# Attention burst: mixed heads ahead of the next scores on TensorE, and ahead of the masks on VectorE

## The chip, the cores and the metric

One core of a Trainium2 chip runs the whole program. The core has a matrix engine (TensorE, PE in the rows), a vector engine (VectorE, DVE), an activation engine (ScalarE, ACT), a general engine (GpSimd, POOL) and a queue that issues transfers (SP). Each engine works through its own list of instructions in order; semaphores tie the lists together. The metric is the device time of one execution in microseconds (us); the number given for a kernel is the median of several runs.

## The reference

One transformer block, on 8 batches of 128 tokens with 128 features: layer norm, cross attention with 16 heads of 64, a residual, a second layer norm, and a mixture of 16 experts (4 chosen for a token) beside one shared expert.

```
qh = split_heads(q @ Wq); kh = split_heads(k @ Wk); vh = split_heads(v @ Wv)
dots = einsum('bhid,bhjd->bhij', qh, kh) * SCALE
dots = where(mask, -max, dots); dots = where(causal, -max, dots)
attn = softmax(dots, axis=-1)
out = einsum('bhij,bhjd->bhid', attn, vh)          # then @ Wo + bo
x = x + attention(layernorm(x), ctx, ctx)
routed += g[:, e] * swiglu(x, w1[e], w2[e], w3[e])  # e = 0..15, g from the top 4 router logits
x = x + routed + shared
```

## The kernel before, in words

The attention runs in 32 steps. A step t is four heads of one batch; eight steps make a pair of batches (p is the pair, s the step in the pair), and the queries, keys and values of the next pair are made in between. What one step's heads go through is spread over several steps of the loop, engine by engine:

- TensorE computes the scores (L955) of steps t+4 and t+5 together in step t, for even t. VectorE adds mask and causal bias to the scores of one step, negates them and keeps each row's minimum (four instructions at L643, each with a read of its accumulator). ScalarE takes the exponentials and their sums (L458, four times two instructions).
- VectorE inverts the sums (L652), GpSimd scales the probabilities with them ("normalise", L343), TensorE turns them over (L965), and ScalarE copies them from PSUM (L479).
- TensorE multiplies them with the values ("mix", L984) for the two steps t-1 and t together, again in even steps; the first mix holds one step only. VectorE copies the mixed heads to SBUF (L628, `take_heads`), and TensorE projects them with Wo (L997) in the odd step that follows. After a batch's last projection VectorE finishes the batch (L661 to L667), which frees the bank for the next batch's first projection.

No scheduler is at work: each engine's list is written out by hand, as a function `step(t)` for each engine. In an even step TensorE's `step` turns one step's probabilities, computes the scores of two later steps, and mixes; VectorE's inverts sums, masks, and copies the mixed heads. In the odd steps between, VectorE also makes the bias of a later batch (L633) and copies keys (L618). In steps 22 to 26 VectorE has the router of the first four batches to do as well (L696 to L765), behind its masks and copies; ScalarE takes the router's exponentials (L472) in step 25, in the middle of its list.

The scores lie in two banks that a mask has to free (`masked`), the mixed heads in one bank that the copy has to free (`heads_ready`). GpSimd also splits the experts' weights into high and low parts (L353, L357) between its normalises. After step 31 the experts follow, 34 units of 512 tokens by one expert.

Of the kernel before, what the change touches and what calls it, by code (L numbers as in the profile page):

```python
# [21 lines left out]
def xattn_moe_program(nc, x, ctx_t, mask, wq, wk, wv, wo, bo, gate_t, expert_bias, experts, out_t):  # L22
# [60 lines left out]
    with ExitStack() as stack:  # L83
# [496 lines left out]
        def _(dve):  # L580
# [44 lines left out]
            def take_heads(n):  # L625
                parts = burst_parts(n)
                dve.wait_ge(heads_made, n + 1)
                nc.vector.tensor_copy(heads_t[:, n % 2, parts].rearrange("p a c t -> p (a c t)"),  # L628
                                      heads_ps[:, parts.start * 2 * T:parts.stop * 2 * T]).then_inc(heads_ready, 1)
# [28 lines left out]
            def finish_batch(b, bb, t):  # L658
                dve.wait_ge(mixed, t + 1)
                dve.wait_ge(xbo_ready, b // 2 + 1)  # L660
                nc.vector.tensor_tensor(y[:, b, :], mixed_ps[:, 0:D], x_bo[:, b, :], ALU.add).then_inc(mixed_free, 1)  # L661
                dve.wait_ge(mixed_free, b + 1)
                nc.vector.bn_stats(y_stats[:, bb, :], y[:, b, :]).then_inc(ln2_steps, 1)
                dve.wait_ge(ln2_steps, 2 * b + 1)
                nc.vector.bn_aggr(y_moments[:, bb, :], y_stats[:, bb, :]).then_inc(ln2_steps, 1)
                dve.wait_ge(ln2_steps, 2 * b + 2)
                nc.vector.tensor_scalar(y_var_eps[:, bb:bb + 1], y_moments[:, bb, 1:2], EPS, None, ALU.add).then_inc(ln2_var, 1)  # L667
# [123 lines left out]
            def step(t):  # L791
                p, s = t // STEPS, t % STEPS
                if t + 2 < ALL_STEPS:
                    invert_sums(t + 2, s + 2)
                if t == 0:
                    ln1_low_part(1)
                if s == 1 and p == PAIRS - 1:
                    finish_batch(2 * p - 1, 1, t - 2)
                if t + LEAD < ALL_STEPS:
                    mask_and_extreme(t + LEAD, s + LEAD, 2 * p + (s + LEAD) // GROUPS)  # L800
                if p < PAIRS - 1:
                    if s in (1, 5):
                        make_bias(2 * p + 2 + s // 4, s // 4)
                if t % 2 == 0:
                    take_heads(t // 2)
                if p < PAIRS - 1:
                    if s % 2 == 1 and s < 7:
                        take_k(s // 2, (p + 1) * UNITS + s // 2, bank[KBANK[s // 2]])
                if s == 5:
                    finish_batch(2 * p, 0, t - 2)  # L810
                if s == 1 and 0 < p < PAIRS - 1:
                    finish_batch(2 * p - 1, 1, t - 2)
                if s == 5 and p < PAIRS - 1:
                    take_k(3, (p + 1) * UNITS + 3, bank[KBANK[3]])
                if s == 7:
                    norm_batch(2 * p, 0)
                if s == 3 and p > 0:
                    norm_batch(2 * p - 1, 1)
                if t == 0:
                    dve.wait_ge(x_loaded[2], 16)  # L820
                    ln1_moments(4, B)
                if t == 2:
                    dve.wait_ge(ln1_rstd, 3)
                    ln1_norm(4, B)
                if t == 5:
                    ln1_low_part(2)
                if t == ROUTER_STEP - 1:
                    split_ln2(0)
                if t == ROUTER_STEP:
                    route_logits(0)  # L830
                if t == ROUTER_STEP + 1:
                    route_pick(0)
                if t == ROUTER_STEP + 2:
                    route_rank(0)
                if t == ROUTER_STEP + 3:
                    route_shift(0)
                if t == ROUTER_STEP + 4:
                    route_weights(0)
                    route_scale(0)
                if t == ROUTER_STEP + 7:  # L840
                    split_ln2(1)
                if t == ALL_STEPS - 2:
                    make_acts(0)
# [31 lines left out]
            for t in range(ALL_STEPS):  # L875
                step(t)
# [30 lines left out]
        def _(pe):  # L907
# [178 lines left out]
            def step(t):  # L1086
                p, s = t // STEPS, t % STEPS
                if t + 1 < ALL_STEPS:
                    turn_probs(t + 1, s + 1)
                if t % 2 == 0:  # L1090
                    if t + LEAD < ALL_STEPS:
                        for ahead in (LEAD, LEAD + 1):
                            scores(t + ahead, s + ahead, p + (s + ahead) // STEPS)
                    mix(t // 2)
                more = p < PAIRS - 1
                q_next, v_now = (p + 1) * UNITS, 4 * p
                if t == 0:
                    pe.wait_ge(ln1_low, 2)
                    pe.wait_ge(rest_split, 1)
                if s == 0 and more:  # L1100
                    pe.wait_ge(v_ready, v_now + 1)
                    make_q(0, p + 1, bank[QBANK[0]])
                if s == 1:
                    if more:
                        pe.wait_ge(v_ready, v_now + 2)
                        make_k(0, p + 1, bank[KBANK[0]])
                    if p > 0:
                        project(t - 2)
                    if more:
                        pe.wait_ge(q_ready, q_next + 1)  # L1110
                    make_v(v_now + 2)
                if s == 2 and more:
                    pe.wait_ge(k_ready, q_next + 1)
                    make_q(1, p + 1, bank[QBANK[1]])
                if s == 3:
                    if more:
                        pe.wait_ge(v_ready, v_now + 3)
                        make_k(1, p + 1, bank[KBANK[1]])
                        pe.wait_ge(q_ready, q_next + 2)
                    project(t - 2)  # L1120
                    make_v(v_now + 3)
                if s == 4 and more:
                    pe.wait_ge(k_ready, q_next + 2)
                    make_q(2, p + 1, bank[QBANK[2]])
                if s == 5:
                    if more:
                        pe.wait_ge(v_ready, v_now + 4)
                        make_k(2, p + 1, bank[KBANK[2]])
                    project(t - 2)
                    if t == ALL_STEPS - 3:  # L1130
                        up_h1(1)
                    if more:
                        pe.wait_ge(q_ready, q_next + 3)
                        make_q(3, p + 1, bank[QBANK[3]])
                        pe.wait_ge(k_ready, q_next + 3)
                        make_k(3, p + 1, bank[KBANK[3]])
                if s == 6 and more:
                    pe.wait_ge(q_ready, q_next + 4)
                    make_v(v_now + 4)
                if s == 7:  # L1140
                    if more:
                        pe.wait_ge(k_ready, q_next + 4)
                        make_v(v_now + 5)
                    project(t - 2)
                if t % 2 == 1:
                    project(t - 1)
                if t == 3:
                    turn_ln1(2)
                if t == 7:
                    pe.wait_ge(ln1_low, 3)  # L1150
                    pe.wait_ge(rest_split, 2)
                if t == ROUTER_STEP - 2:
                    turn_ln2(0)
                if t == ROUTER_STEP - 1:
                    pe.wait_ge(router_loaded, 32)
                    pe.wait_ge(ln2_raw, 1)
                    make_logits(0, 4)
                if t == ROUTER_STEP + 5:
                    pe.wait_ge(logits_taken, 1)
                    turn_gates(0)  # L1160
                if t == ROUTER_STEP + 6:
                    pe.wait_ge(v_ready, 2 * B)
                    turn_ln2(1)
                if t == ALL_STEPS - 4:
                    pe.wait_ge(masked, ALL_STEPS)
                    pe.wait_ge(ln2_low, 1)
                    up_h1(0)
                    up_h3(0)
                if t == ALL_STEPS - 2:
                    pe.wait_ge(ln2_raw, 2)  # L1170
                    up_h3(1)
                if t == ALL_STEPS - 1:
                    mix(BURSTS - 1)
                    up_h1(2)
                    project(t)
# [67 lines left out]
```

## Time and profile before

| | |
|---|---|
| median of 3 runs | 194.31 us (194.08 to 194.70) |
| profiled execution | 194.21 us |
| span of its instructions | 192.4 us |
| mean granted TensorE clock | 0.997 of full speed |
| busy share: PE, PE weight load, DVE, ACT, POOL | 96%, 81%, 71%, 68%, 62% |
| chain that ended last, by engine | PE 74%, DVE 11%, ACT 8%, issue 3%, POOL 2% |

Busy shares are means over stages: the attention loop takes roughly the first 113 us of the span, the experts the rest. A matmul's record reaches past the moment at which the next one may start, so TensorE's starts tell more than its busy time. "Idle before" and the name behind an arrow say how long an engine stood still before an instruction and whose work ended that.

### The profile page before, as it was taken

The page shows a single profiled execution, that of the slowest core. Times are in us where ns is not written, and L with a number is a line of the kernel's source. Part 1 is how long each engine was busy: PE and PEld are TensorE (multiplying, and loading weights), DVE is VectorE, ACT ScalarE, POOL GpSimd, SP SyncE. Part 2 cuts the span into 40 slices and gives each one's busy share as a digit, 9 for nine tenths or more (in the row PEclk, how much of TensorE's full clock was granted, in tenths as well). Part 3 has the DMA queues.
Part 4 walks back from the last instruction along what each step waited for, and adds up shares of the span by engine and source line. Part 5 has one row for each costly group of instructions (what it writes and reads, how often), then busy time and mean ns, then how long its engine had stood idle before and what let it go on. Part 6 is the DMA issues. An engine that isn't in the chain of part 4 may idle for free.

```text
span 192.4 us, 4279 instructions
## 1 busy us (share of the span) xinstructions
PE 185.2 (96%) x1387; PEld 156.3 (81%) x1387; DVE 136.5 (71%) x528; ACT 131.8 (68%) x405; POOL 119.5 (62%) x134
## 2 busy tenths in 40 slices
PE   6997999999999999999999999999999999999993
PEld 6995889988899888999877868787778888888882
DVE  2878975986658656766988368879897656666680
ACT  2667988879978698877897964544546556556561
POOL 2398489579965566573666774766565466656630
PEclk9999999999999999999999999999999999999998
DMA  5988920000000000000000097424100496330001
GB/s 184 268 249 244 375 85 0 0 5 2 3 0 2 3 2 0 3 0 3 2 0 5 9 264 227 138 80 126 39 0 10 160 308 204 131 126 2 0 0 55
DMA packets 11157, 15.95 MB, mean 83 GB/s; under 512 B 1120, under 2 KB 5856, under 8 KB 11136
## 3 DMA queue, kind: packets, MB, share of 16 engines
q1 hardware_dynamic: 10848, 15.29, 25.3%
q10 hardware_dynamic: 288, 0.39, 0.7%
q8 instruction: 11, 0.18, 0.4%
q14 instruction: 10, 0.08, 0.1%
HBM read 15.09 MB, written 0.59 MB: 81 GB/s over the span
## 4 chain that ended last, share of the span: by engine, by line
PE 74%; DVE 11%; ACT 8%; issue 3%; POOL 2%; DVEq 0%; POOLq 0%
PE bank L910 12%; PE bank L911 11%; PE bank L912 11%; PE bank L955 7%; PE bank L984 7%; PE bank L997 6%; PE bank L965 6%; ACT probs L458 4%; PE bank L1075 3%; PE bank L1074 3%; PE bank L1077 3%; PE bank L1004 3%; DVE bank L785 2%; DVE ctx_hl L789 2%; DVE probs L643 1%
## 5 line engine op out<-in xcount | busy, mean ns | idle before, releaser
L418 POOL TENSOR_TENSOR ctx<-x_sb,gates_all 128x512 f32<-128x512 f32 x32 | 41.6, 1300 | 28.4 <-ACT x_sb L492 19.1
L343 POOL TENSOR_TENSOR probs<-probs,row_inv 128x512 f32<-128x512 f32 x32 | 33.4, 1042 | 29.8 <-DVE row_inv L652 29.8
L458 ACT ACTIVATE probs<-probs,row_min 128x128 f32<-128x128 f32 x128 | 49.6, 396 | 0.0
L643 DVE CUSTOM_DVE_ANT_0 probs<-bank,bias 128x128 f32<-128x128 f32 x128 | 29.1, 285 | 14.5 <-PE bank L955 14.4
L789 DVE TENSOR_TENSOR ctx_hl<-bank,wv_hl 128x512 fp32r<-128x512 f32 x34 | 23.5, 690 | 15.6 <-ACT wv_hl L498 15.5
L498 ACT ACTIVATE wv_hl<-bank 128x512 fp32r<-128x512 f32 x34 | 20.4, 599 | 16.3 <-DVE bank L785 15.3
L492 ACT ACTIVATE x_sb<-bank 128x512 f32<-128x512 f32 x34 | 20.3, 596 | 16.1 <-PE bank L912 15.2
L458 ACT ACTIVATION_READ_ACCUMULATOR probs<-probs,row_min 128x1 f32 x128 | 25.0, 195 | 0.0
L785 DVE TENSOR_TENSOR bank<-bank,ctx 128x512 f32<-128x512 f32 x32 | 22.2, 694 | 1.5 <-PE bank L912 0.9
L479 ACT ACTIVATE probs_t<-bank 128x512 f32<-128x512 f32 x32 | 19.0, 593 | 6.1 <-PE bank L965 5.9
L965 PE MATMUL bank<-ident,probs 128*128 128x128 f32 x128 | 19.7, 276 | 0.9 <-ACT probs_t L479 0.4
L910 PE MATMUL bank<-normed_h,w_own_h 128*128 128x512 f32 x48 | 19.8, 413 | 0.0
L997 PEld LDWEIGHTS bank<-wo_sb,heads_t 128*128 128x128 f32 x128 | 17.2, 191 | 3.2 <-DVE heads_t L628 1.2
L997 PE MATMUL bank<-wo_sb,heads_t 128*128 128x128 f32 x128 | 19.3, 279 | 0.4 <-DVE heads_t L628 0.4
L955 PE MATMUL bank<-k_sb,q_sb 64*128 64x128 f32 x256 | 18.6, 284 | 1.0 <-DVE q_sb L656 0.9
L911 PE MATMUL bank<-normed_l,w_own_h 128*128 128x512 f32 x48 | 19.1, 398 | 0.0
L912 PE MATMUL bank<-normed_h,w_own_l 128*128 128x512 f32 x48 | 18.9, 394 | 0.0
L955 PEld LDWEIGHTS bank<-k_sb,q_sb 64*128 64x128 f32 x256 | 15.6, 187 | 4.0 <-issue 2.0
L910 PE MATMUL bank<-normed_h,wq_hl 128*128 128x256 f32 (+1 forms) x52 | 18.4, 354 | 0.2 <-DVE bank L785 0.2
L984 PE MATMUL bank<-probs_t,v 128*64 128x128 f32 x256 | 17.7, 279 | 0.0
L965 PEld LDWEIGHTS bank<-ident,probs 128*128 128x128 f32 x128 | 14.7, 141 | 2.9 <-POOL probs L343 1.4
L911 PE MATMUL bank<-normed_l,wq_hl 128*128 128x256 f32 (+1 forms) x52 | 16.9, 325 | 0.0
(133 smaller groups left out, 405.1 us busy)
## 6 DMA issues: line engine op xcount, KB each, us to landing
gates_all<-gates_scratch SPq DMA_DIRECT2D x32, 256.0 KB, 3.8
w_raw<-experts SPq DMA_DIRECT2D x1, 3264.0 KB, 12.0
w_raw<-wq SPq DMA_DIRECT2D x2, 256.0 KB, 4.5
w_raw<-wv SPq DMA_DIRECT2D x2, 256.0 KB, 7.2
wo_sb<-wo SPq DMA_DIRECT2D x1, 512.0 KB, 8.4
out_t<-normed_t SPq DMA_DIRECT2D x2, 256.0 KB, 2.9
x_sb<-x SPq DMA_DIRECT2D x2, 128.0 KB, 3.7
w_raw<-wk ACTq DMA_DIRECT2D x1, 256.0 KB, 4.1
```

Of the source, the lines that this page charges most:

```text
L343: nc.gpsimd.tensor_tensor(at, at, over(row_inv[:, s % 2], T), ALU.mult).then_inc(probs_ready, 1)
L418: nc.gpsimd.tensor_tensor(gated[:, k % 2, :], silu[:, k % 2, :], gates_all[:, g % RING, :], ALU.mult).then_inc(gated_done, 1)
L458: last = nc.scalar.activation(at, at, ACT.Exp, scale=-1.0, bias=row_min[:, s % 2, h:h + 1], accum_out=row_sum[:, s % 2, h:h + 1])
L643: last = nc.vector.tensor_tensor_reduce(out=probs[:, s % 4, h, :], in0=scores_ps[h % 2][:, (s % 2 * 2 + h // 2) * T:(s % 2 * 2 + h // 2 + ...
L789: nc.vector.tensor_tensor(acts_l[:, k % ACTS // 2, k % 2, :], acts_bank(k)[:], f32(acts_h[:, k % ACTS // 2, k % 2, :]), ALU.subtract).then ...
L910: nc.tensor.matmul(out, w_hi, m_hi, start=start, stop=False)
L911: nc.tensor.matmul(out, w_hi, m_lo, start=False, stop=False)
L912: return nc.tensor.matmul(out, w_lo, m_hi, start=False, stop=stop)
L955: last = nc.tensor.matmul(scores_ps[o][:, (s % 2 * 2 + c) * T:(s % 2 * 2 + c + 1) * T], q_sb[rows, j, bb * T:(bb + 1) * T], k_sb[rows, j, ...
L965: last = nc.tensor.transpose(probs_t_ps[:, i * T:(i + 1) * T], probs[:, s % 4, i, :], ident[:])
L984: last = nc.tensor.matmul(heads_ps[rows, (2 * part + c) * T:(2 * part + c + 1) * T], v[:, bb, head * HEAD_DIM:(head + 1) * HEAD_DIM], prob ...
L997: last = nc.tensor.matmul(mixed_ps[:, 0:D], heads_t[:, n % 2, part, c, :], wo_sb[:, 2 * g + c, :], start=(g == 0 and c == 0), stop=(g == G ...
```

## The change

In even steps TensorE's mix of steps t-1 and t stands in front of the scores of steps t+4 and t+5, where it stood behind them. On VectorE `take_heads` of an even step stands in front of the masks of step t+4, where it stood behind them (and behind the making of a bias, which happens in odd steps alone). No instruction is added, removed or resized.

```diff
@@ VectorE, step(t)
                 if s == 1 and p == PAIRS - 1:
                     finish_batch(2 * p - 1, 1, t - 2)
+                if t % 2 == 0:
+                    take_heads(t // 2)
                 if t + LEAD < ALL_STEPS:
                     mask_and_extreme(t + LEAD, s + LEAD, 2 * p + (s + LEAD) // GROUPS)
                 if p < PAIRS - 1:
                     if s in (1, 5):
                         make_bias(2 * p + 2 + s // 4, s // 4)
-                if t % 2 == 0:
-                    take_heads(t // 2)
@@ TensorE, step(t)
                 if t % 2 == 0:
+                    mix(t // 2)
                     if t + LEAD < ALL_STEPS:
                         for ahead in (LEAD, LEAD + 1):
                             scores(t + ahead, s + ahead, p + (s + ahead) // STEPS)
-                    mix(t // 2)
```

On TensorE, steps 24 and 25 of the program; `k_sb,q_sb` are the scores, `probs_t,v` the mix, `ident,probs` the turning, `wo_sb,heads_t` the projection (a minus is before, a plus now), before:

```order
 L965 MATMUL bank<-ident,probs 128x128 x4
-L955 MATMUL bank<-k_sb,q_sb 128x128 x8
-L984 MATMUL bank<-probs_t,v 64x128 x8
-L965 MATMUL bank<-ident,probs 128x128 x4
-L997 MATMUL bank<-wo_sb,heads_t 128x128 x2
```

and now:

```order
+L984 MATMUL bank<-probs_t,v 64x128 x8
+L955 MATMUL bank<-k_sb,q_sb 128x128 x8
+L965 MATMUL bank<-ident,probs 128x128 x4
+L997 MATMUL bank<-wo_sb,heads_t 128x128 x2
+L910 MATMUL bank<-wv_hl,ctx_hl 128x512
```

The scores moved behind the mix; what follows the two is as it was. The same happens in all 14 even steps that have scores (0 to 26).

On VectorE, step 22, where the router begins, before; `probs,row_min` are the masks, `heads_t` the copy of the mixed heads, `logits` to `top` the router, `row_inv` the next step's inverted sums:

```order
323 L643 ISA probs,row_min<-bank,bias 128x128
324 L643 ISA row_min 128x1
325 L628 COPY heads_t<-bank 128x512
326 L696 COPY logits<-bank 128x64
327 L699 TENSOR_TENSOR biased<-logits,ebias_sb 128x64
328 L702 MAX top<-biased 128x8 x4
329 L652 RECIPROCAL row_inv<-row_sum 128x4
```

and now:

```order
314 L679 CAST normed_h<-normed_t 128x512
315 L681 TENSOR_TENSOR normed_l<-normed_t,normed_h 128x512
316 L652 RECIPROCAL row_inv<-row_sum 128x4
317 L628 COPY heads_t<-bank 128x512
318 L643 ISA probs,row_min<-bank,bias 128x128
319 L643 ISA row_min 128x1
```

The copy moved ahead of all four masks, so the router and the next inversion stand right behind the last mask, where they stood behind the copy.

## Rows read from the trace of the kernel before

**Rows 1.** Two stretches: busy us (instructions) of PE, PEld, DVE, ACT, POOL; then clock

```profile
24.60:95.20 70.60, 70.56 (x709) 63.22 (x709) 49.57 (x266) 57.81 (x222) 48.34 (x61) 1.00 0.01 5
95.20:112.70 17.50, 16.37 (x152) 13.12 (x151) 12.55 (x69) 15.77 (x58) 12.39 (x16) 1.00 0.12 35
```

**Rows 2.** Timeline of PE, step 20: start us, us, engine line op tiles

```profile
75.80 1.16 PE L955 MATMUL bank<-k_sb,q_sb 64*128 64x128 f32 x16
76.89 1.09 PE L984 MATMUL bank<-probs_t,v 128*64 128x128 f32 x16
77.91 0.39 PE L910 MATMUL bank<-normed_h,wq_hl 128*128 128x256 f32 x1
```

**Rows 3.** Timeline of DVE, step 20; in brackets idle before and its releaser

```profile
77.01 0.29 DVE L643 CUSTOM_DVE_ANT_0 probs<-bank,bias 128x128 f32<-128x128 f32 x1 [1.57 <-PE bank L955]
...
77.86 0.08 DVE L643 DVE_READ_ACCUMULATOR2_ANT row_min<- 128x1 f32 x1
78.03 0.69 DVE L628 COPY heads_t<-bank 128x512 f32<-128x512 f32 x1
78.64 0.17 DVE L652 RECIPROCAL row_inv<-row_sum 128x4 f32<-128x4 f32 x1
```

**Rows 4.** Timeline of all engines, steps 0 to 2, where the loop begins

```profile
19.48 1.16 PE L955 MATMUL bank<-k_sb,q_sb 64*128 64x128 f32 x16
...
20.57 0.66 PE L984 MATMUL bank<-probs_t,v 128*64 128x128 f32 x8
...
21.16 0.39 PE L910 MATMUL bank<-normed_h,wq_hl 128*128 128x256 f32 x1
...
22.03 0.86 DVE L585 BATCH_NORM_STATS2 stats<-x_sb 128x6 f32<-128x128 f32 x4
...
24.64 0.66 PE L965 MATMUL bank<-ident,probs 128*128 128x128 f32 x4 [0.20 <-POOL probs L343]
```

**Rows 5.** Timeline of all engines, step 9, a batch's first projection

```profile
47.23 0.17 DVE L652 RECIPROCAL row_inv<-row_sum 128x4 f32<-128x4 f32 x1
...
47.61 1.04 POOL L343 TENSOR_TENSOR probs<-probs,row_inv 128x512 f32<-128x512 f32 x1
...
48.14 0.66 DVE L633 SCALAR_TENSOR_TENSOR bias<-mask_u,causal 128x128 f32<-128x128 uint8 x1
...
49.32 0.28 DVE L661 TENSOR_TENSOR y<-bank,x_bo 128x128 f32<-128x128 f32 x1
...
49.74 0.68 PE L997 MATMUL bank<-wo_sb,heads_t 128*128 128x128 f32 x4
```

**Rows 6.** Timeline of DVE, steps 22 to 24

```profile
91.43 0.29 DVE L643 CUSTOM_DVE_ANT_0 probs<-bank,bias 128x128 f32<-128x128 f32 x1 [0.99 <-PE bank L955]
...
93.89 0.16 DVE L652 RECIPROCAL row_inv<-row_sum 128x4 f32<-128x4 f32 x1
...
97.02 0.29 DVE L643 CUSTOM_DVE_ANT_0 probs<-bank,bias 128x128 f32<-128x128 f32 x1 [0.31 <-PE bank L955]
```

**Rows 7.** Timeline of POOL, steps 23 and 25

```profile
94.13 1.04 POOL L343 TENSOR_TENSOR probs<-probs,row_inv 128x512 f32<-128x512 f32 x1 [1.09 <-DVE row_inv L652]
...
99.81 1.04 POOL L343 TENSOR_TENSOR probs<-probs,row_inv 128x512 f32<-128x512 f32 x1 [1.02 <-DVE row_inv L652]
```

**Rows 8.** Timeline of PE, steps 24 to 26

```profile
95.22 0.66 PE L965 MATMUL bank<-ident,probs 128*128 128x128 f32 x4
...
100.91 0.66 PE L965 MATMUL bank<-ident,probs 128*128 128x128 f32 x4 [0.17 <-POOL probs L343]
```

**Rows 9.** Who PE waited for, 16 to 118 us: us in total, times, longest

```profile
PE bank L997 <- DVE heads_t L628: 0.4, 2, 0.2
```

**Rows 10.** Timeline of ACT, step 25

```profile
99.11 0.39 ACT L458 ACTIVATE probs<-probs,row_min 128x128 f32<-128x128 f32 x1
```

**Rows 11.** The chain that ended last, 96 to 126 us: start us, us, what

```profile
102.58 0.26 ACT route L472
...
112.66 0.63 PE bank L965 x4
```

## The prediction

> **What bounds the kernel now.** I read the stretches first. From 24.60 to 95.20 us TensorE is busy 70.56 of 70.60 us, at full clock; from there to 112.70 us it is busy 16.37 of 17.50 us [rows 1]. So in most of the loop there is no TensorE stall to win back, and a reordering of its work can only cost; in the last seven steps some stalls exist. Then I read who TensorE waited for: the copy of the mixed heads, twice, 0.4 us in all [rows 9], in steps 25 and 27. That is what the change shortens. Then the chain that ended last: from ScalarE's router exponential at 102.58 us on it is ScalarE without a pause until TensorE takes over at 112.66 us [rows 11]. So the loop's last part is not bound by the heads, but by when VectorE delivers the router's input to ScalarE. Last I read the timelines around one even step, to see what VectorE does in the shadow of TensorE's burst, and around the few places where TensorE starts with its input just made.
>
> **The change, part by part.** In step 20 the scores start at 75.80, the mix at 76.89, the next product at 77.91 [rows 2]: scores take 1.09 us, the mix 1.02 us, the drains between them included. Nothing is added, so the pair still takes 2.11 us, if a mix followed directly by scores drains as the trace's other changes of tile do; that order isn't in the trace. The two starts that are, 1.09 and 1.02 us, already hold one drain each, so I take 0, with 0.05 us a burst up or down as the bound (14 bursts: 0.7 us either way; nearest to 0 since both directions of the other changes look alike).
>
> On VectorE the masks start 1.21 us after the scores do (75.80 to 77.01), take 0.85 us until the last accumulator read (77.86), then the copy waits for the mix until 78.03 and takes 0.61 us until the inversion at 78.64 [rows 2, 3]. So the inversion starts 2.84 us after the burst. Now: the mix ends 1.09 us earlier, the copy starts 78.03 - 1.09 - 75.80 = 1.14 us after the burst and ends at 1.75; scores start 1.02 us later, so the masks start at 1.02 + 1.21 = 2.23, after a wait of 0.48 us, and the inversion at 2.23 + 0.85 = 3.08 us. Before, the longer of VectorE's two pieces (0.85) lay under TensorE's second piece and the shorter (0.61) stuck out behind the burst; now the shorter lies under it and the longer sticks out. **All of VectorE's work behind an even step comes 0.24 us later.** That is the core of the forecast. What is queued behind: the inversion of the next step (GpSimd's normalise and so TensorE's turning wait for it), the next mask, the bias, the key copies that TensorE's next products wait for, and the batch's finish or the router.
>
> In most steps this 0.24 us falls into VectorE's own waits (1.57 us before the next masks in step 20 [rows 3]) and TensorE doesn't see it. The later masks themselves cost nothing while the exponentials start late enough: tightest is step 28, masks from 97.02 + 0.85 = 97.87, exponentials from 99.11 us [rows 6, 10], 1.2 us of cover against a shift of 1.02. If that cover went, ScalarE would start them later, in front of its wait for the router. The places where it isn't hidden:
>
> - Loop start. The first mix holds one step: 20.57 to 21.16, 0.59 us [rows 4]. The scores move from 19.48 to 20.07, so the masks can't start before 20.07 + 1.21 = 21.28, and the statistics follow at 22.13 instead of 22.03 us. Behind them stand the inversion and the normalise for which TensorE waits at 24.64 [rows 4]. Cost 0.10 us (bounds 0 and 0.24).
> - First projection of a new batch, steps 9 and 17. TensorE's projection at 49.74 starts 0.14 us after VectorE's `y` has freed the bank (49.32 + 0.28 = 49.60) [rows 5]: it is late already. The delay reaches `y` through the bias, whose end (48.80) lies 0.15 us behind the end of GpSimd's normalise (48.65) [rows 5]. An inversion at 47.23 + 0.24 = 47.47 ends at 47.64, and normalise follows such an end by 0.08 us (93.89 + 0.16 to 94.13 [rows 6, 7]), so at 47.72 where it was 47.61: it waited for GpSimd's own work before, and moves by 0.11 us alone. I take 0.11 us for step 9. Step 17 has the same row of waits with GpSimd free, so normalise moves by the whole 0.24, but the key copy has a little slack before it; 0.15 us. Bounds 0 and 0.24 for each.
> - The fourth key product of steps 5 and 13 waits for a key copy behind the same bias: 0 to 0.15 us each, 0.05 us for both.
> - Step 22, where the router begins. VectorE comes from the masks at 91.43, which waited for the scores, through copy and router to the inversion at 93.89 [rows 6] without slack; GpSimd starts at 94.13, having waited 1.09 us, and ends at 95.17 [rows 7]; TensorE turns the result at 95.22 [rows 8]. So 0.24 us here is 0.24 us of TensorE.
> - Step 24. The masks at 97.02 [rows 6] again wait for scores that come 1.02 us later, and the 0.24 us of step 22 are in them. What follows them moves by 0.24 us more: the normalise at 99.81 [rows 7] and the turning at 100.91, where TensorE already waited for GpSimd [rows 8], and with the router's next part ScalarE's exponential at 102.58 and the chain to 112.66 [rows 11]. Another 0.24 us. In step 26 VectorE is no longer on this chain, so no third time.
>
> What the change wins: the copy starts 1.09 us earlier, so TensorE's two waits of 0.2 us go [rows 9]. But what is late next is the turning at 100.91, which waits for GpSimd [rows 8], and after it ScalarE's chain. Value 0 on the path.
>
> On GpSimd's part in the bias: in row terms the bias ended behind the normalise, not a fixed time after its own start [rows 5]. The Trainium skill ("SBUF — State Buffer", section "Who interferes with whom") says that GpSimd and a VectorE operation with two SBUF inputs hold a shared port pair as a lock, and the later one waits until the first is done. By that rule the bias moves with normalise, 0.11 us in step 9; without it, it would move with VectorE by 0.24 us, and the sum would be about 0.2 us larger over the two places. The trace agrees with the rule by the 0.15 us behind 48.65.
>
> Sum: 0.10 + 0.11 + 0.15 + 0.05 + 0.24 + 0.24 = 0.89 us. The profiled execution took 194.21 us, so 195.10; it lies 0.10 us under the median of the runs (194.31), so I forecast **195.2 us**, 0.46% slower. Behind 112.66 us nothing is reordered, and the experts start later by what the loop lost.
>
> **The rivals.**
>
> 1. Hidden. VectorE's 0.24 us fall into waits everywhere, TensorE stays the bound, time 194.3 to 194.6 us. For it: TensorE has no idle time for 70 us [rows 1], and VectorE waits 0.99 to 1.57 us in front of most even masks [rows 3, 6]. Against it: the turnings at 95.22 and 100.91 start 0.05 and 0.06 us after the normalise has ended (95.17 and 100.85) [rows 7, 8].
> 2. Faster. The earlier copy ends TensorE's two waits for the heads [rows 9]. Records overstate busy time, so the 0.4 us may be up to twice as much in starts, and the wait of 0.17 us at 100.91 could go with them if VectorE's router were not delayed. Price 0.4 to 0.9 us: 193.6 us. It decides if the turnings from step 26 on are not bound by GpSimd and ScalarE after all. Against it: ScalarE is without a pause to 112.66 [rows 11].
> 3. More of the same. Each of the tight places costs its upper bound: 0.24 in the loop start, twice 0.24 at the first projections, twice 0.15 at the key products, twice 0.24 at the router: 1.5 us, 195.8 us. For it: TensorE is saturated, so each stall adds. Against it: the bias moved by less than VectorE does.
>
> **How the numbers follow.** Forecast 0.60, hidden 0.20, faster 0.07, more of the same 0.13. The forecast's own range is 194.8 (the two router places and little else, 0.5 us) to 195.5 us. The range for 8 in 10 reaches into the hidden case and the third: 194.4 to 195.8 us; the bound of 0.7 us for the drains would alone reach further, but I give it little weight. A measurement of this kernel tells about 0.3% (0.58 us) from no change. Slower by more: most of the forecast and all of the third, 0.66. Within: the rest of the forecast and the hidden case, 0.28. Faster by more: 0.06.
>
> **What would show it.** Right: in an even step of the middle the copy starts about 1.14 us after the burst, masks 2.23 and the inversion 3.08 us after it, with about half a microsecond of VectorE idle between copy and masks; TensorE's waits for the heads are gone and those for GpSimd's probabilities have grown; relative to before, TensorE's turning of step 24 is about 0.24 us further behind than that of step 22, the chain at ScalarE's router exponential 0.24 us more, and the same amount stands at the end of the loop and of the run. Wrong: a burst that isn't 2.11 us long (drains), inversions that don't move, or a loop end that comes earlier than before by the heads' waits.

## The result and the profile after

The changed kernel took **196.08 us** (median of 11 runs, 195.00 to 197.22), the kernel before 194.31 us beside it (11 runs, 194.04 to 195.65). The ratio is 1.0078, 95% interval 1.0055 to 1.0102: slower by 1.77 us, where 0.89 us (195.2 us) was forecast and 195.8 us was the upper end of the range. The direction was right, the size was half of what came.

The profiled execution took 196.03 us (span 194.2 us) against 194.21 us (192.4 us) before, 1.82 us more. The first question is where these stand. First the even step that the forecast was worked out on. The timeline of PE and then of DVE, after, step 20 (start us, us, engine line op tiles; in brackets idle before and its releaser):

```profile
76.04 1.09 PE L984 MATMUL bank<-probs_t,v 128*64 128x128 f32 x16
77.06 1.16 PE L955 MATMUL bank<-k_sb,q_sb 64*128 64x128 f32 x16
78.15 0.38 PE L910 MATMUL bank<-normed_h,wq_hl 128*128 128x256 f32 x1
```
```profile
77.18 0.69 DVE L628 COPY heads_t<-bank 128x512 f32<-128x512 f32 x1 [1.50 <-PE bank L984]
78.27 0.29 DVE L643 CUSTOM_DVE_ANT_0 probs<-bank,bias 128x128 f32<-128x128 f32 x1 [0.40 <-ACT probs L458]
...
79.12 0.18 DVE L652 RECIPROCAL row_inv<-row_sum 128x4 f32<-128x4 f32 x1
```

They answer to [rows 2, 3]. The burst lasts from 76.04 to 78.15, 2.11 us as before. The copy comes 1.14, the masks 2.23 and the inversion 3.08 us after the burst's start; before it was 2.84 us. Between copy and masks VectorE stands still: the record of the copy overlaps the pause, so the row shows 0.40 us where the starts give 0.48. The row names ScalarE because its exponentials end at the same moment; in each of the 14 even steps that have scores the first mask starts 1.21 us after them, as it did in step 20 before, so it is the scores that the masks wait for.

Then the part where the router begins. PE's turnings and GpSimd's normalise, after, steps 23 to 26, which answer to [rows 7, 8]:

```profile
94.61 1.04 POOL L343 TENSOR_TENSOR probs<-probs,row_inv 128x512 f32<-128x512 f32 x1 [1.34 <-DVE row_inv L652]
...
100.54 1.04 POOL L343 TENSOR_TENSOR probs<-probs,row_inv 128x512 f32<-128x512 f32 x1 [1.27 <-DVE row_inv L652]
```
```profile
95.70 0.66 PE L965 MATMUL bank<-ident,probs 128*128 128x128 f32 x4
...
100.79 0.68 PE L997 MATMUL bank<-wo_sb,heads_t 128*128 128x128 f32 x4 [0.58 <-DVE y L661]
101.64 0.55 PE L965 MATMUL bank<-ident,probs 128*128 128x128 f32 x3 [0.17 <-POOL probs L343]
```

The turning of step 24 is at 95.70 (before 95.22), that of step 26 at 101.64 (before 100.91). The chain that ended last, after, which answers to [rows 11] (start us, us, what):

```profile
103.31 0.26 ACT route L472
...
113.38 0.63 PE bank L965 x4
```

Both are 0.72 to 0.73 us later than before [rows 11]. The profiled execution of the changed kernel happened to begin its loop 0.15 us earlier, so the loop itself lost 0.87 us. Who PE waited for, after, 16 to 118 us (us in total, times, longest), beside [rows 9]:

```profile
PE bank L965 <- ACT probs_t L479: 0.6, 1, 0.6
PE bank L997 <- DVE y L661: 0.6, 1, 0.6
PE bank L965 <- POOL probs L343: 0.5, 2, 0.3
```

The waits for the heads are gone. In the same step 25 TensorE now waits 0.58 us for `y`, and then for GpSimd all the same.

So the loop did what was forecast. The rest, 1.1 us, arose in the experts, where the two kernels have the same instructions in the same order. From 113.38 to 141.3 us after, the shift stays at 0.70 to 0.72 us and TensorE has no gap. Two stretches of before and of after (columns as in [rows 1]; the first line of each is the stretch that ends at the event below, the second starts there):

```profile
112.70:140.60 27.90, 27.90 (x148) 21.93 (x149) 22.98 (x53) 14.02 (x26) 16.75 (x16) 1.00 0.44 132
140.60:192.40 51.80, 48.60 (x213) 38.54 (x211) 33.25 (x54) 27.62 (x47) 27.30 (x21) 0.99 0.27 93
```
```profile
113.40:141.30 27.90, 27.90 (x148) 21.92 (x149) 22.97 (x53) 14.00 (x26) 16.75 (x16) 1.00 0.44 130
141.30:194.20 52.90, 48.60 (x213) 38.56 (x211) 34.41 (x54) 27.65 (x47) 27.21 (x21) 1.00 0.27 91
```

The first stretch is the same length in both, the second is 1.1 us longer, with the same 48.60 us of PE, and DVE 1.16 us busier with the same 54 instructions. One of them has become longer. Before, then after, timelines of POOL, DVE and PE around it:

```profile
140.66 1.39 POOL L418 TENSOR_TENSOR ctx<-x_sb,gates_all 128x512 f32<-128x512 f32 x1 [0.67 <-ACT x_sb L492]
...
140.66 0.23 DVE L755 SCALAR_TENSOR_TENSOR route<-route,below 128x64 f32<-128x64 f32 x1
...
142.15 0.50 PE L910 MATMUL bank<-normed_h,wq_hl 128*128 128x512 f32 x1 [0.15 <-DVE bank L785]
```
```profile
141.36 1.29 POOL L418 TENSOR_TENSOR ctx<-x_sb,gates_all 128x512 f32<-128x512 f32 x1 [0.67 <-ACT x_sb L492]
...
141.37 1.36 DVE L755 SCALAR_TENSOR_TENSOR route<-route,below 128x64 f32<-128x64 f32 x1
...
143.99 0.50 PE L910 MATMUL bank<-normed_h,wq_hl 128*128 128x512 f32 x1 [1.29 <-DVE bank L785]
```

L755 is the last product of the router's weights for the second half of the tokens, a VectorE operation on 128x64 numbers whose two operands both lie in SBUF. It begins together with GpSimd's gate multiply L418. Before, by the trace's own times, VectorE began 5 ns behind GpSimd (140.662 and 140.657) and took 228 ns, and GpSimd took 1392 ns in place of its usual 1292. After, VectorE began 8 ns behind (141.366 and 141.358) and took 1365 ns, until GpSimd was through, which kept its 1292 ns. VectorE's next operations, and TensorE behind them, came 1.1 us later, in a part where TensorE has nothing to catch up with. The runs of both kernels fall in two groups that fit this, though only one execution of each has a trace: before, 10 of 11 lie at 194.04 to 194.71 and one at 195.65; after, 4 of 11 at 195.00 to 195.55 and 7 at 196.03 to 197.22.

### The profile page after: what moved, and what is told of

It is laid out like the page before. It is cut to its first block, busy times and chain, and to the rows that moved or that the text cites. A ratio compares the mean times of both kernels' runs of the same rounds, so it can differ in the third digit from the quotient of the medians.

```text
span 194.2 us, 4279 instructions
## 1 busy us (share of the span) xinstructions
PE 185.0 (95%) x1387; PEld 155.6 (80%) x1387; DVE 138.2 (71%) x528; ACT 131.4 (68%) x405; POOL 119.3 (61%) x134
## 4 chain that ended last, share of the span: by engine, by line
PE 69%; DVE 10%; ACT 9%; POOL 5%; issue 4%; DMA 1%; DVEq 0%; POOLq 0%; ACTq 0%
PE bank L910 12%; PE bank L911 10%; PE bank L912 10%; PE bank L955 7%; PE bank L984 7%; PE bank L965 6%; PE bank L997 5%; ACT probs L458 4%; PE bank L1075 3%; PE bank L1074 3%; PE bank L1077 3%; POOL ctx L418 2%; POOL probs L343 2%; DMA x_sb<-x 1%; DVE probs L643 1%
## 5 line engine op out<-in xcount | busy, mean ns | idle before, releaser
L418 POOL TENSOR_TENSOR ctx<-x_sb,gates_all 128x512 f32<-128x512 f32 x32 | 41.5, 1297 | 29.6 <-ACT x_sb L492 20.3
L628 DVE COPY heads_t<-bank 128x512 f32<-128x512 f32 (+1 forms) x17 | 11.2, 659 | 15.1 <-PE bank L984 15.1
L965 PE MATMUL bank<-ident,probs 128*128 128x128 f32 x128 | 19.7, 277 | 1.4 <-ACT probs_t L479 0.6
L997 PE MATMUL bank<-wo_sb,heads_t 128*128 128x128 f32 x128 | 19.1, 277 | 0.7 <-DVE y L661 0.6
L997 PEld LDWEIGHTS bank<-wo_sb,heads_t 128*128 128x128 f32 x128 | 17.2, 191 | 3.3 <-issue 2.1
L965 PEld LDWEIGHTS bank<-ident,probs 128*128 128x128 f32 x128 | 14.6, 141 | 3.7 <-POOL probs L343 2.0
```

Of the source, the lines that this page charges most:

```text
L418: nc.gpsimd.tensor_tensor(gated[:, k % 2, :], silu[:, k % 2, :], gates_all[:, g % RING, :], ALU.mult).then_inc(gated_done, 1)
L965: last = nc.tensor.transpose(probs_t_ps[:, i * T:(i + 1) * T], probs[:, s % 4, i, :], ident[:])
L997: last = nc.tensor.matmul(mixed_ps[:, 0:D], heads_t[:, n % 2, part, c, :], wo_sb[:, 2 * g + c, :], start=(g == 0 and c == 0), stop=(g == G ...
```

## The experiments

The theory: the loop costs 0.9 us by the forecast's own terms, and the rest is a near-tie of L755 with GpSimd's multiply, lost in some runs of either kernel. The rivals: the loop costs more than the trace of one execution shows; or the change makes the experts slower in a way of its own.

**The tie taken out of both kernels.** L755 moves one unit of the experts later, with all its operands (e1 from the kernel before, e2 from the changed one):

```diff
 route_weights(1)
-    so_far()
-    then(nc.vector.scalar_tensor_tensor(out=route.., in0=route.., scalar=1.0, in1=below.., ..))
 route_scale(1)
+    if n == 1:
+        so_far()
+        then(nc.vector.scalar_tensor_tensor(out=route.., in0=route.., scalar=1.0, in1=below.., ..))
```

> The kernel before, with one router operation of VectorE (L755, the weights of the second half of the tokens, two inputs in SBUF) done one expert unit later, in a stretch where GpSimd stands idle. Theory A (the time lost behind the loop is that operation's meeting with GpSimd's gate multiply, which starts within 0.01 us of it and then holds it for 1.1 us or not): 194.1 to 194.5 us, and no run above 195. Theory B (what is lost behind the loop comes from the later loop end itself, or from elsewhere in the experts): 194.3 us with an odd run near 195.6, as before.

> The changed kernel with the same operation one unit later. Theory A: the loop's 0.87 us alone, so 0.87 us over e1, about 195.1 to 195.3 us, runs within 0.7 us of each other, and in the trace the same shift at TensorE's last turning (113.4 us) and at the end. Theory B: about 196.1 us again, runs from 195.0 to 197.2, with a further shift of some 1.1 us behind the loop.

Measured on one chip: e1 194.11 us (12 runs, 193.46 to 194.42), e2 195.06 us (12 runs, 194.49 to 195.78), 0.95 us apart. The kernel before had 194.70 us there (35 runs, 193.86 to 196.12); the ratios to it are 0.9957 (0.9935 to 0.9980) and 1.0012 (0.9988 to 1.0036). The moved product in e1, timelines of POOL and DVE:

```profile
140.74 1.29 POOL L418 TENSOR_TENSOR ctx<-x_sb,gates_all 128x512 f32<-128x512 f32 x1 [0.67 <-ACT x_sb L492]
```
```profile
141.76 0.35 DVE L759 SCALAR_TENSOR_TENSOR route<-route,below 128x64 f32<-128x64 f32 x1
```

It was to find GpSimd idle; it begins when GpSimd has 0.27 us left, and takes 0.35 us. No run of e1 lies above 194.42. The runs of e2 spread over 1.29 us where 0.7 was expected, but show no second group, while 15 of the 35 runs of the kernel before lie above 195.0 (no clear gap divides these 35). So the kernel before seems to lose the tie too, and the change without the tie costs 0.95 us.

**The change in some of its steps.** e5 and e6 are e1 with the change in the steps below 22 alone and from 22 on alone:

```diff
+if t % 2 == 0 and (t < 22):   # e6: t >= 22; on VectorE, and with the mix on TensorE
+    take_heads(t // 2)
```

> e1 with the change in steps 0 to 20 alone. Theory A, by the places counted one by one: +0.10 at the loop start, +0.11 at step 9's and +0.15 at step 17's first projection, so 0.35 us over e1. A rival that puts the whole cost on the router steps: 0 over e1; one that puts it evenly on 14 bursts: 11/14 of 0.87, 0.68 us over e1.

> e1 with the change in steps 22 to 26 alone. Theory A: +0.24 at step 22's late inversion and +0.24 at step 24's, so 0.5 us over e1. All on the router steps: 0.87; evenly on the bursts: 3/14 of 0.87, 0.19 us over e1.

Measured beside e1: e5 194.40 us and e6 194.40 us (12 runs each), 0.29 us more each. In the trace of e5, TensorE's turnings fall back against e1 by 0.09 us at the loop start, 0.13 at step 9 and 0.15 at step 17, and by nothing from step 22 on (and by 0.10 at step 8, where the changed kernel and e2 lose at most 0.02; why stays open). In e6 they fall back by 0.247 and 0.245 us at steps 24 and 26 and by nothing before. The span of e6 is 0.51 us longer, so its profiled execution has the expected 0.5, its median 0.3. The two together (0.58) make less than e2's 0.95; medians of such groups carry some 0.1 to 0.2 us of scatter (an estimate from the spread of the runs). In the traces the loop, from TensorE's second turning to its last, grows against e1 by 0.50 us in e5, by 0.49 in e6 and by 0.89 in e2, so there the halves add up but for the 0.10 us of step 8. What a step costs is therefore read from the turnings, not from the medians.

**One half of the change alone.** e3 is e1 with the copy ahead of the masks, TensorE as before; e4 is e1 with the mix ahead of the scores, VectorE as before.

> e1 with VectorE's half of the change alone: the copy stands ahead of the masks, but the mix still behind the scores. Theory A (what counts is how much of VectorE's work sticks out behind TensorE's burst): copy at 2.23 us after the burst's start, masks at 2.84, next inversion at 3.69 instead of 2.84, 0.85 us late where the whole change is 0.24 late; at the tight places that is 0.4 (start), 0.7 (steps 5, 9, 13, 17 each), 0.2 (21), 0.85 (22 and 24 each), 0.3 (26): about 5.5 us over e1, 199.6 us (198.5 to 200). Rival C (the cost lies in TensorE's new order, its drains or later scores): as e1, 194.1.

> e1 with TensorE's half alone: mix ahead of the scores, masks still ahead of the copy. Theory A: masks at 2.23 us, copy at 3.08, next inversion at 3.69 us after the burst's start, 0.85 us late as in e3: about 5 us over e1, 199.2 us (198 to 200). Rival C: e1 and the change's loop cost, 195.0.

Measured: e3 199.64 us (4 runs; ratio to before 1.0252, 1.0219 to 1.0284), e4 200.02 us (4 runs; 1.0276, 1.0243 to 1.0308). Who PE waited for, 16 to 118 us, in e3 and then in e4 (L997 and L965 have other line numbers there):

```profile
PE bank L1000 <- DVE y L661: 2.1, 3, 0.7
PE bank L968 <- POOL probs L343: 1.9, 4, 0.7
```
```profile
PE bank L998 <- DVE heads_t L628: 1.9, 2, 1.1
PE bank L966 <- POOL probs L343: 1.5, 3, 0.7
```

In either, both of VectorE's pieces stand behind the burst: 0.85 of masks and 0.61 of copy after 2.23 us, so that by the forecast's sum the inversion comes 3.69 us after the burst's start, 0.85 later than before; the traces show 3.68 us in e3 and 3.69 in e4, one burst each. The turnings at the two router places fall back by 0.84 us each in e3 and by 0.85 and 0.84 in e4. That is the 0.24 us of the forecast made larger by the same sum, and it comes out at the same places; being larger it also reaches others, as expected (and step 8, 0.20 us, which wasn't). For e4 0.8 us less was expected than came. Its loop grows by as much as e3's (5.76 and 5.68 us against e1); its heads are copied late, and TensorE waits for them up to 1.1 us, which the expectation had no term for.

**The tie lost in the kernel before.** e7 is the kernel before with one small operation of VectorE ahead of L755, so that GpSimd is first:

```diff
     then(nc.vector.reciprocal(below[:, bs, :], below[:, bs, :]))
     so_far()
+    then(nc.vector.tensor_scalar(route_red[:, bs], route_red[:, bs], 1.0, None, ALU.mult))
+    so_far()
     then(nc.vector.scalar_tensor_tensor(out=route.., in0=route.., scalar=1.0, in1=below.., ..))
```

> The kernel before, with one small operation of VectorE (128x4) put in front of L755, so that GpSimd's gate multiply always starts first. Theory A: L755 takes 1.2 to 1.4 us instead of 0.23, in every run, and the kernel about 1.1 us more than the runs of before that met GpSimd well: 195.2 to 195.5 us with no run under 194.8. Theory B: as before, with 0.1 us for the added operation.

Measured: 195.77 us (12 runs, 195.19 to 196.75; ratio 1.0053, 1.0028 to 1.0078), the kernel before 194.44 us on that chip (23 runs, 17 at 193.91 to 194.66 and 6 at 195.23 to 195.89). Timelines of POOL, DVE and PE in e7, where the product has line 757:

```profile
140.96 1.33 POOL L418 TENSOR_TENSOR ctx<-x_sb,gates_all 128x512 f32<-128x512 f32 x1 [0.67 <-ACT x_sb L492]
...
141.16 1.20 DVE L757 SCALAR_TENSOR_TENSOR route<-route,below 128x64 f32<-128x64 f32 x1
...
143.62 0.50 PE L912 MATMUL bank<-normed_h,wq_hl 128*128 128x512 f32 x1 [1.33 <-DVE bank L787]
```

The loop is untouched, the wait of 1.3 us that the changed kernel showed is there, and no run lies under 195.19 us. The median is 0.3 us above the 195.2 to 195.5 expected; the extra operation takes 0.2 us of VectorE, which the expectation left out.

**The changed kernel on another chip.** e8 is the changed kernel as it is.

> The changed kernel itself, beside the kernel before on the same chip. Theory A: two groups of runs about 1.1 us apart (195.0 to 195.4, and 196 to 197), as those of before (194.2 and 195.3); group by group 0.9 us between the kernels, and medians between 0 and 2 us apart by how the runs fall. Theory B: the whole set 1.8 us above before's.

Measured: 195.32 us (12 runs, ten at 194.98 to 195.59, two at 196.39 and 196.47; ratio 1.0046, 1.0024 to 1.0067), 0.88 us over the kernel before. POOL and DVE in its profiled execution, which took 195.13 us:

```profile
141.57 1.39 POOL L418 TENSOR_TENSOR ctx<-x_sb,gates_all 128x512 f32<-128x512 f32 x1 [0.67 <-ACT x_sb L492]
```
```profile
141.58 0.23 DVE L755 SCALAR_TENSOR_TENSOR route<-route,below 128x64 f32<-128x64 f32 x1
```

VectorE began 4 ns behind, took 228 ns, and GpSimd gave way (1387 ns). The span is 0.90 us longer than before, as much as the loop lost. By these groups the same kernel loses the tie in 7 of 11 runs on one chip and in 2 of 12 on another, so the share isn't fixed by the kernel. Whether the change had a part in the 7 of 11 on the first chip, where the kernel before lost it in 1 of 11, stays open.

**The same place with one operand.** In e12 the changed kernel leaves the product out and has a sum over one of its operands in its place.

```diff
-then(nc.vector.scalar_tensor_tensor(out=route.., in0=route.., scalar=1.0, in1=below.., ..))
+then(nc.vector.tensor_reduce(route_red[:, bs], route[:, bs, :], AX_X, ALU.add))
```

> The changed kernel, with VectorE's scalar_tensor_tensor of the second half's router weights (two operands from SBUF, L755) replaced by a sum over one of these operands at the same place in VectorE's list; the product of the weights is left out, all else is done. In the traces so far the replaced operation took 228 ns where it began before or at most 5 ns behind GpSimd's gate multiply, and about 1.2 to 1.4 us where it began 8 ns or more behind it; sums over one operand took 205 to 220 ns wherever they stood. Theory (a shared port, wanted only by an operation that reads two operands from SBUF): about 0.21 us whichever of the two engines begins first, GpSimd's multiply stays at about 1.29 us, no 1.29 us wait of TensorE for L785, and no run in an upper group: median 195.2 (0.9 over before, the loop's share), runs from 194.9 to 195.7. Rival (whatever VectorE begins beside GpSimd's multiply there waits until it is done, or the wait is for something that the product's data need): in the runs where GpSimd is first the operation takes 1.2 to 1.4 us, and part of the runs lies at 196.0 or above, as for the changed kernel itself.

Measured: 195.26 us (5 runs, 195.00 to 195.39; ratio 1.0045, 1.0031 to 1.0059), the kernel before 194.38 us (8 runs). POOL and DVE:

```profile
141.47 1.29 POOL L418 TENSOR_TENSOR ctx<-x_sb,gates_all 128x512 f32<-128x512 f32 x1 [0.67 <-ACT x_sb L492]
```
```profile
141.48 0.22 DVE L755 TENSOR_REDUCE route_red<-route 128x4 f32<-128x64 f32 x1
```

VectorE again began 4 ns behind. In e8 the product at that distance made GpSimd 0.1 us longer; the sum leaves it at 1291 ns. No run is in an upper group, and 0.88 us over the kernel before remain, the loop's share. The five runs say little by themselves: at 2 lost of 12 none lost in five is nothing rare, and none of the 8 runs of the kernel before beside them lies in an upper group either. GpSimd's duration is the firmer sign. What a sum does when GpSimd is clearly first isn't in this trace; e10's, below, has it.

**The traces side by side.** From TensorE's second turning to its last the loop takes 93.74 to 93.77 us in the three traces without the change (before, e1, e7) and 94.64 to 94.66 us in the four with it (after, e2, e8, e12). From the last turning to the end it is 79.72 to 79.76 us where VectorE's operation was not held (before, e8, e12), 80.86 and 80.93 us where it was (after, e7), and 79.47 to 79.58 us where it was moved (e1, e2). So the change costs the loop 0.9 us in each of its traces, and a lost tie costs 1.1 us whichever kernel loses it. That answers both rivals.

**A faster version, and one that failed.** e9 is e1 with ScalarE's router exponential (L472) one step later, where ScalarE no longer waits for VectorE's router:

```diff
-                if t == ROUTER_STEP + 3:
+                if t == ROUTER_STEP + 4:
                     route_exps(0)
```

> e1 with ScalarE's router exponential one step later (behind step 26's exponentials), so that ScalarE no longer waits 1.35 us for the router in the middle of its list. If ScalarE's chain alone set the loop's end (theory A for before): about 0.3 us less than e1, 193.8 us, since the turnings of steps 26 to 28 then wait for GpSimd. If the wait costs nothing: as e1.

Measured: 193.83 us (11 runs, 193.68 to 195.16), the kernel before 195.25 us on that chip (16 runs); ratio 0.9947 (0.9923 to 0.9971). It is faster than the kernel before; the changed kernel has no runs on that chip. Most of it seems to be the tie, which falls against the kernel before there (9 of its 16 runs lie above 195.0); in the traces the exponential gives 0.25 us at the turning of step 30 against e1. Two of its runs, at 194.95 and 195.16, lie 1.1 and 1.3 us above the median though L755 is out of the tie. They have no trace, and why they are longer stays open; so a run that is 1.1 us longer need not have lost this tie.

e10 is e9 with VectorE's router parts of steps 22 to 26 behind the next step's inversion, so that the inversion needn't wait for them; e11 is e10 with the change.

```diff
+if t == ROUTER_STEP + 1:   # behind the inversion of step t; the part stood at the end of step t - 1
+    route_logits(0)        # and likewise the four parts that follow it, each one step later
```

> e9 with VectorE's router work of steps 22 to 26 moved behind the next step's inversion, so that normalise and turning no longer wait for the router. Theory A (the inversion's lateness is what the turnings of steps 24 to 27 wait for): their waits go, TensorE saves part of the 1.8 us that its starts lose between 95 and 113 us: 0.6 to 1.2 us under e1, 193.0 to 193.5 us. Otherwise: as e9.

> e10 with the change in all steps. Theory A: the router steps are no longer tight, so 0.24 us of VectorE falls into slack there, and only the start and steps 9 and 17 cost: 0.35 us over e10. If the change costs the same wherever it stands: 0.9 us over e10.

Measured: e10 196.97 us (6 runs, 196.62 to 197.99; ratio 1.0112, 1.0078 to 1.0145), 3.1 us slower than e9 where a gain was expected; e11 197.68 us (6 runs, 196.73 to 198.25; 1.0134, 1.0096 to 1.0172), 0.7 us more where 0.35 was expected. The trace shows why, in POOL, DVE and PE of e10, steps 24 and 25:

```profile
96.00 1.08 POOL L343 TENSOR_TENSOR probs<-probs,row_inv 128x512 f32<-128x512 f32 x1 [1.45 <-DVE row_inv L652]
97.04 1.00 POOL L357 TENSOR_TENSOR wk_hl<-w_raw,wq_hl 128x384 fp32r<-128x384 f32 x1
99.86 1.04 POOL L343 TENSOR_TENSOR probs<-probs,row_inv 128x512 f32<-128x512 f32 x1 [1.83 <-DVE row_inv L652]
```
```profile
96.21 0.95 DVE L713 TENSOR_TENSOR scan_a<-ties 128x64 f32<-128x64 f32 x1
97.08 0.21 DVE L714 TENSOR_REDUCE n_above<-above 128x4 f32<-128x64 f32 x1
97.32 0.80 DVE L716 TENSOR_TENSOR scan_b<-scan_a 128x64 f32<-128x64 f32 x1
...
99.93 1.05 DVE L726 TENSOR_TENSOR scan_b<-scan_a 128x64 f32<-128x64 f32 x1
```
```profile
99.76 0.71 PE L998 MATMUL bank<-wo_sb,heads_t 128*128 128x128 f32 x4 [1.47 <-DVE heads_t L628]
...
102.04 1.20 PE L998 MATMUL bank<-wo_sb,heads_t 128*128 128x128 f32 x4 [0.87 <-DVE y L661]
```

An inversion releases GpSimd's normalise. The router part that now follows the inversion runs beside it, and its operations with two operands in SBUF, 0.23 us long elsewhere, wait until GpSimd is through: 0.95, 0.80 and 1.05 us. Between them stands the case that e12's trace lacks: the sum L714, with one operand in SBUF, begins 0.04 us behind GpSimd's L357 and takes 0.21 us, while L716, with two, begins 0.28 us behind it and takes 0.80, until 98.12 us where GpSimd ends at 98.04. The masks and the copy behind them are late, TensorE stands still for 1.47 and 0.87 us, and as it begins again its granted clock is down. Stretches of e10 (columns as in [rows 1]):

```profile
101.00:103.00 2.00, 1.13 (x5) 0.99 (x5) 1.78 (x9) 0.60 (x1) 0.35 (x1) 0.75 0.00 0
103.00:105.00 2.00, 2.00 (x14) 1.67 (x14) 1.93 (x10) 0.88 (x3) 1.21 (x2) 0.50 0.00 0
105.00:107.00 2.00, 2.00 (x30) 1.71 (x27) 1.87 (x11) 1.40 (x9) 1.29 (x2) 0.90 0.04 12
```

From 103 to 105 us TensorE is busy throughout at 0.50, the lower of its two levels (1.2 GHz). With the parts of the stretches on either side (0.75 and 0.90) that is some 3.4 us at the lower level. This cause is read from the trace; no run took the lock away from e10. In e11 the term of step 22 vanished as expected (turning of step 24: 0.00 us against e10), but 0.18 us came back at step 26, and the medians of six scattered runs decide no more.

## Why the prediction was right and wrong

- **Wrong: "Behind 112.66 us nothing is reordered, and the experts start later by what the loop lost."** This step failed. It took a uniform delay for a harmless one. The trace of before had the two rows of the near-tie at 140.66 us, GpSimd's multiply at 1.39 us instead of 1.29, and only 0.15 us of TensorE's waiting behind it. In the trace of after the distance is 8 ns in place of 5 and the tie is lost, for 1.1 us. Among the runs of before, the one of 11 at 195.65 us had probably lost it too. The sum should have carried a term of 0 or 1.1 us there, for either kernel, and the range have reached to 197. With e1 and e2 the term is gone and 0.95 us are left; in e8 the median is 0.88 and the profiled execution 195.13 us, where the sum said 195.10. So the loop's part came as summed, and whether the median lay inside the range hung on how many runs lost the tie, for which the forecast had no term.
- **Loop start**, 0.10 forecast: the turning falls back by 0.098 us. **Step 9**, 0.11: 0.109. **Step 17**, 0.15: 0.143. **Step 22**, 0.24: 0.243. **Step 24**, 0.24: 0.251. All are read at the turning of the step behind, and again in e5 and e6, each in the half that has it. Step 17's 0.15 was chosen between bounds rather than summed, so its closeness is partly luck.
- **Key products**, 0.05 for both: what is left of 0.87 after these five is 0.03 us. The turnings show 0.02 of it at step 5 and nothing at step 13.
- **Drains**, 0: the burst is 2.11 us in both orders. This was the widest of the bounds (0.7 us either way), and the trace closes it.
- **The shadow**, inversion 3.08 instead of 2.84 us after the burst: as measured, and e3 and e4 confirm the sum at 3.69.
- **The heads' waits** are worth nothing: they went, and GpSimd's normalise and ScalarE's chain were late next. That `y` would hold TensorE in step 25 for 0.58 us wasn't said; it added nothing, since TensorE then waited for the same normalise in any case.
- **The rivals.** "Hidden" and "faster" fall with e1 and e2. "More of the same" (195.8 us) came nearest to the median, but by other means: only the two router places cost their upper bound, which the forecast has at the same 0.24; the others cost 0.10, 0.11, 0.14 and 0.02 us in place of 0.24 and 0.15.
- On the shared port, the rule that the prediction took from the Trainium skill ("SBUF — State Buffer", section "Who interferes with whom") for the bias, 0.11 us at step 9, held: in the trace of after its end moves by 0.10 us, as GpSimd's normalise does (0.09), where VectorE's inversion moves by 0.22. The same section says that the order of issue decides which engine blocks, and that an operation of VectorE with one SBUF input outside its two-port modes isn't concerned. L755 and L714 agree (e7, e12, e10), and so do the 0.95 and 1.05 us of e10. Where the records' starts are 4 or 5 ns apart they don't tell the order: VectorE won from behind. The rule should have been asked of every operation of VectorE with two SBUF inputs beside GpSimd, not of the bias alone.

What stays open is what tips the tie in a given run, and so why the kernel before loses it, by the times of its runs, in 1 of 11, 6 of 23, some 15 of 35, some 9 of 16 and none of 8. Only profiled executions show it directly; for other runs it is inferred from their times and from its absence in e1, e2, e5, e6 and e12. The two long runs of e9 warn that times alone don't prove it.

## What to carry to other kernels

When a change delays everything by the same amount, look in the trace of before for two engines that start within some ns of each other on a shared resource: such a pair can fall either way and belongs into the range, or is best moved apart (0.6 us of median here on a chip that often loses it). Between two engines that hand work to and fro, put the longer piece of the one in the shadow of the other; of the two orders here the one with the longer piece sticking out costs 0.10 to 0.25 us at each of the five places where that engine is waited for. Read what each step of a change costs from the shift of one repeated instruction through the trace, since medians of a few runs don't resolve 0.2 us.

## What the runs showed that was not expected

A start 4 or 5 ns behind GpSimd still won the port (228 ns, GpSimd 0.1 us longer), in two traces; one 8 ns behind lost it (1365 ns). The distance of the starts doesn't decide alone: L711, which directly follows another two-operand operation (L710) that has begun 0.11 us ahead of GpSimd, starts 15 and 18 ns behind GpSimd in the traces of before and after and takes 0.22 us, but 25 ns behind it in e9 and takes 1.35. The router's other operations are caught too, in both kernels, and TensorE shows no gap behind them. From the chain that ended last, before and then after:

```profile
130.00 1.21 DVE scan_a L713
```
```profile
130.72 1.20 DVE scan_a L713
```

And a delay of VectorE on TensorE's path can cost more than itself: in e10 two stalls of 1.47 and 0.87 us were followed by some 3.4 us at 0.50 of the clock.
